# A gated attention and experts block on one core: the last shared up product behind the experts, and a fourth batch summed by ACT and PE

## Chip, cores and metric

The kernel runs on one core of a Trainium2 chip, in one launch. The metric is the device time of that launch in microseconds (us). Before the change it is 378.82 us, the median of three runs (376.96 to 379.21).

## What is computed

The input x has 8 batches of 128 tokens with 256 numbers each. First comes gated cross attention, then a mixture of experts with a shared expert:

```python
x = x + tanh(g_xattn) * cross_attention(layernorm(x), ctx, mask)      # 16 heads of 8
# the second part, on xn = layernorm(x), 1024 tokens x 256
probs = softmax(xn @ gate_w.T)                     # 64 experts
topk_w, topk_idx = top_k(probs, 6)                 # weights divided by their sum
h = silu(xn @ w1[e].T)                             # 176 inner, each expert on its own tokens
routed_out = sum over the 6 experts of topk_w * (h @ w2[e].T)
g, u = split(xn @ shared_gate_up.T)                # 352 inner each
shared_out = (silu(g) * u) @ shared_down.T
x = x + tanh(g_ffn) * (routed_out + shared_out)
```

All of it is in float32.

## The kernel before

Each engine has its own program, and they meet at semaphores: `wait_ge` waits until a semaphore has reached a count, `then_inc` counts it up. The order of the work is written out by hand.

The first half of the time is attention, step by step over 128 pairs of batch and head. Behind it each token row, its six experts and its place are written by POOL into a table `slots` in DRAM, sorted by expert (the dispatch, line 619).

**The shared expert.** Its inner width of 352 is cut into three blocks of 128, 128 and 96, the tokens into two halves of 512, so there are six up products j = 0 to 5; j = 2 and j = 5 have the block of 96. `shared_up(j)` on PE (line 1184) makes the gate and the up part in two PSUM banks, 3 and 4 for even j, 5 and 6 for odd j (`up_bank`). `shared_tanh(j)` on ACT (line 746) takes a tanh of the gate part, and `shared_hidden(j)` on DVE (lines 914 and 915) makes the hidden rows `s_h` of that block; the semaphore `sh_done` counts them. Products 0 to 2 stand among the last attention work, 3 to 5 behind it, between the small products that count the tokens of each expert and plan the tiles (lines 1299 to 1305):

```python
            shared_up(4)
            make_plan(0)
            shared_up(5)
            pe.wait_ge(lim_done, 1)
            pe.wait_ge(sh_done, 2 * SC - 1)     # SC is 3: hidden 0 to 4 are made
```

`shared_down(b)` (line 1190) multiplies the hidden rows of batch b with the down weights, three matmuls of 128 x 256; batches 0 to 3 need hidden 0 to 2, batches 4 to 7 need hidden 3 to 5.

**The experts** go in 33 pairs of tiles: 32 pairs of experts, and one pair for two overfull ones. `experts(engine, stages)` runs a list of stages over the pairs with a lead each. On PE these are `transpose_rows` (two pairs ahead, line 1324), `first_product` (one ahead, lines 1336 and 1340, into bank 3 or 4) and `second_product` (lines 1354 and 1355). ACT copies the transposed rows into `xe` (line 798), takes a tanh (805) and copies the result into `y_sb` (812); DVE makes the hidden rows `hs` (1089, 1092) and the index of each result row (1063 to 1068); SP loads rows (482) and weights (469); POOL scatters the results with an indirect DMA into `routed` in DRAM (656).

**The end.** When all scatters have landed, SP loads for each batch b its six result rows per token, `y6[:, b]` (line 532), in the order of b. Two paths add them to `x_sb`, with the weights `ww` that DVE makes (1005 to 1008):

- DVE (batches 0, 2, 4, 6, 7): `shared_add(b)` (line 920) adds the down product from PSUM, and then six operations of 128 x 256 add weight times row (line 1123). `DOWN_ON_DVE` says how many down products must be done before each add.
- ACT with PE (batches 1, 3, 5, `ON_PE`): PE leaves the down product in PSUM and adds x by an identity matmul (line 1195); ACT scales the six rows (842) and counts `weighted`; PE adds them by six identity matmuls (1392) and counts `summed`; ACT copies the sum into `x_sb` (816, `take_sum`). ACT takes the sum of a batch after it has scaled the next one.

SP stores the batches in the order of b, each when it is made (line 535; `mixed_by` says by which path).

Of the kernel before, what the change touches and what calls it, by code (L numbers as in the profile page):

```python
# [5 lines left out]
def build_gated_block(nc, x, ctx_in, mask, g_xattn, g_ffn, wq, bq, wk, bk, wv, bv, gate, w_pair, w_main, w_tail, sgu, sd, out):  # L6
# [22 lines left out]
    SC = sd.shape[1]  # L29
# [15 lines left out]
    with es:  # L45
# [3 lines left out]
        def sem(name):  # L49
            return es.enter_context(nc.semaphore(name))  # L50
# [107 lines left out]
        def ps(name, banks):  # L158
# [50 lines left out]
        sg_ready, sth_done, sh_done, sdn_ready = [sem(n) for n in (  # L209
            "sg_ready", "sth_done", "sh_done", "sdn_ready")]  # L210
# [100 lines left out]
        def experts(eng, stages, over_values=None):  # L311
            for n in range(-max(L_ROWS, L_LOAD), PAIRS):
                if n == PAIRS - 1 - L_LOAD and over_values:
                    over_values()
                for lead, f in stages:
                    if 0 <= n + lead < PAIRS:
                        f(Pair(n + lead))
# [14 lines left out]
            return w_sb2[:, slot, i * WE + W1:(i + 1) * WE]  # L332

        def up_bank(j):
            return 3 + 2 * (j % 2)

        def down_bank(b):
            number, half = {0: (1, 0), 2: (1, 1), 4: (2, 0), 6: (2, 1), 7: (4, 0), 1: (7, 0), 3: (6, 0), 5: (0, 0)}[b]
            return bank[number][:, half * T:half * T + T]

        DOWN_ON_DVE = {0: 2, 2: 2, 4: 4, 6: 4, 7: 5}

        def expert_of(e, i, over):
            return over[i] if e.over() else e.tile(i)
# [1 line left out]
        def first(e, n):  # L346
            return e.v < n

        ON_PE = (1, 3, 5)

        def mixed_by(b):
            side = b in ON_PE
            return mixed[side], sum((b2 in ON_PE) == side for b2 in range(b + 1))

# [345 lines left out]
        def _(act):  # L700
# [40 lines left out]
            def shared_tanh(j):  # L741
                act.wait_ge(sg_ready, j + 1)
                if j >= 2:
                    act.wait_ge(sh_done, j - 1)
                n_p = S_PART[j % SC]
                act.activation(s_th[0:n_p, j % 2, :], bank[up_bank(j)][0:n_p, :], ACT.Tanh, scale=0.5).then_inc(sth_done, 1)
# [3 lines left out]
            for a in range(STEPS + 2):  # L750
                if a in blanks_at:
                    n = 4 * blanks_at[a]
# [24 lines left out]
                if gq is not None:  # L777
                    b, g = divmod(gq, 4)
# [35 lines left out]
            def take_sum(n):  # L814
                act.wait_ge(summed, n + 1)
                act.activation(x_sb[:, ON_PE[n], :], down_bank(ON_PE[n]), ACT.Copy).then_inc(mixed[1], 1)

            for j in range(2, 2 * SC):
                shared_tanh(j)
            experts(act, [(L_X, take_x), (L_S1, tanh), (0, take_y)])  # L820
            act.wait_ge(plan_done, 1)
            n_over = act.value_load(plan[0:1, 2 * NOV:2 * NOV + 1], min_val=0, max_val=NOV)
            for r in range(4):
# [14 lines left out]
            act.wait_ge(weights_done, 1)  # L838
            for n, b in enumerate(ON_PE):
                act.wait_ge(y6_in[b], 16)  # L840
# [3 lines left out]
                if n:  # L844
                    take_sum(n - 1)
            take_sum(len(ON_PE) - 1)


        @block.vector
        def _(dve):  # L850
            n = [0]

            def link(ins):
                n[0] += 1
                ins.then_inc(dv, 1)
                dve.wait_ge(dv, n[0])
# [52 lines left out]
            def shared_hidden(j):  # L909
                nb, c = divmod(j, SC)  # L910
                n_p = S_PART[c]
                g_ps, u_ps = bank[up_bank(j)][0:n_p, :], bank[up_bank(j) + 1][0:n_p, :]
                dve.wait_ge(sth_done, j + 1)
                link(dve.scalar_tensor_tensor(s_gg[0:n_p, j % 2, :], s_th[0:n_p, j % 2, :], 1.0, g_ps, ALU.add, ALU.mult))
                dve.scalar_tensor_tensor(s_h[0:n_p, c, nb * 512:(nb + 1) * 512], s_gg[0:n_p, j % 2, :], tg[0:n_p, 2:3], u_ps,  # L915
                                         ALU.mult, ALU.mult).then_inc(sh_done, 1)

            def shared_add(b):
                dve.wait_ge(sdn_ready, DOWN_ON_DVE[b])
                dve.tensor_tensor(x_sb[:, b, :], x_sb[:, b, :], down_bank(b), ALU.add).then_inc(acc_done, 1)  # L920
# [10 lines left out]
            for a in range(STEPS + 2):  # L931
# [39 lines left out]
                if a < NA:  # L971
                    dve.wait_ge(a_done, a + 1)
                    b, h = divmod(a, H)
# [4 lines left out]
                b, phase = divmod(a - BACK - 1, 16)  # L978
                if a == LAST_BACK + 1:
                    b, phase = B - 1, 0  # L980
# [65 lines left out]
                c = dve.value_load(plan[0:1, NOV + i:NOV + i + 1], min_val=0, max_val=B)  # L1046
                last = find(i, c * E + e)
            last.then_inc(over_at, 1)
            for j in range(4, 2 * SC):
                shared_hidden(j)  # L1050

            over_e, over_lim = [], []

# [40 lines left out]
                last.then_inc(hs_done, 1)  # L1094

            experts(dve, [(L_S1, hidden), (L_X, indices)], load_plan)
            n_over = dve.value_load(plan[0:1, 2 * NOV:2 * NOV + 1], min_val=0, max_val=NOV)
            for r in range(4):
                dve.wait_ge(y_out[r], 16 * ((TILES - r + 3) // 4))
# [14 lines left out]
            weights()  # L1114
            for b in DOWN_ON_DVE:
                shared_add(b)
            dve.wait_ge(weights_done, 1)
            dve.wait_ge(acc_done, B - len(ON_PE))
            for b in range(B):
# [11 lines left out]
        def _(pe):  # L1131
# [41 lines left out]
            def shared_up(j):  # L1173
                nb, c = divmod(j, SC)
                pe.wait_ge(xt_done, 4 * (nb + 1))
                if j == 0:
                    pe.wait_ge(ld_shared, 32)
                    pe.wait_ge(exp_done, NP)
                    pe.wait_ge(os_done, NG)
                if j >= 2:  # L1180
                    pe.wait_ge(sh_done, j - 1)
                for half in range(2):
                    for k in range(TC):
                        last = mm(bank[up_bank(j) + half][0:S_PART[c], :], sgu_sb[:, k, half, c, 0:S_PART[c]],  # L1184
                                  xt[:, k, nb * 512:(nb + 1) * 512], start=(k == 0), stop=(k == TC - 1))
                last.then_inc(sg_ready, 1)

            def shared_down(b):
                for c in range(SC):
                    last = mm(down_bank(b), s_h[0:S_PART[c], c, b * P:(b + 1) * P], sd_sb[0:S_PART[c], c, :],  # L1190
                              start=(c == 0), stop=(c == SC - 1 and b not in ON_PE))
                if b not in ON_PE:
                    last.then_inc(sdn_ready, 1)
                else:
                    mm(down_bank(b), ident[:, :], x_sb[:, b, :], start=False, stop=False)
# [9 lines left out]
            for a in range(STEPS):  # L1205
                if a < NA:
                    b, h = divmod(a, H)
# [17 lines left out]
                if p is not None:  # L1225
                    b, h = divmod(2 * p, H)
# [11 lines left out]
                if gq is not None:  # L1238
                    b, g = divmod(gq, 4)
# [69 lines left out]
            begins(0)  # L1309
            shared_up(4)  # L1310
            make_plan(0)
            shared_up(5)
            pe.wait_ge(lim_done, 1)
            pe.wait_ge(sh_done, 2 * SC - 1)

            def transpose_rows(e):
                r = e.r % RR
# [9 lines left out]
            def first_product(e):  # L1327
                slot = e.r % WR
                pe.wait_ge(w_in[slot], 16 * (e.use(WR) + 1) + (48 if e.over() else 0))
                pe.wait_ge(xe_done, e.v + 1)  # L1330
                if not first(e, 2):
                    pe.wait_ge(hs_done, e.v - 1)
                h = bank[3 + e.r % 2]
                for i in range(2):
                    for k in range(TC):
                        mm(h[:, i * P:(i + 1) * P], w_inner(slot, i, k), xe[:, e.r % 2, i * TC + k, :],  # L1336
                           start=(k == 0), stop=(k == TC - 1))
                for k in range(TC):
                    for i in range(2):
                        last = mm(h[64 * i:64 * i + 64, 2 * P:3 * P], w_inner(slot, i, k, True), xe[:, e.r % 2, i * TC + k, :],  # L1340
                                  start=(k == 0), stop=(k == TC - 1))
                last.then_inc(s1, 1)

            def second_product(e):
                slot = e.r % WR
                pe.wait_ge(hs_done, e.v + 1)
                if first(e, 1):
                    pe.wait_ge(sh_done, 2 * SC)
                elif first(e, 2):
                    pe.wait_ge(plan_done, 1)  # L1350
                else:
                    pe.wait_ge(y_done, e.tile(0) - 2)
                for i in range(2):
                    mm(y_bank(e, i), hs[:, e.r % 2, i * P:(i + 1) * P], w_outer(slot, i), start=True, stop=False)  # L1354
                    mm(y_bank(e, i), hs[:, e.r % 2, (2 + i) * P:(3 + i) * P], w_outer(slot, i, True),  # L1355
                       start=False, stop=True).then_inc(s2, 1)

            experts(pe, [(L_X, transpose_rows), (L_S1, first_product), (0, second_product)])
            pe.wait_ge(plan_done, 1)
            pe.wait_ge(y_done, E)  # L1360
            for b in DOWN_ON_DVE:
                shared_down(b)
            shared_down(ON_PE[0])
            n_over = pe.value_load(plan[0:1, 2 * NOV:2 * NOV + 1], min_val=0, max_val=NOV)
            pe.wait_ge(y_done, TILES)
            pe.sem_inc(v_s2, 1)
# [72 lines left out]
```

## Time and profile before

| | us |
|---|---|
| median of three runs | 378.82 |
| lowest, highest | 376.96, 379.21 |
| profiled execution, its own time | 379.08 |
| its span, first to last instruction | 377.2 |
| PE busy (matmuls) | 323.7 (86%) |
| DVE busy | 235.5 (62%) |
| POOL busy | 189.4 (50%) |
| ACT busy | 163.8 (43%) |

The times of the rows below are microseconds from the start of the span. The profiled execution took 1.88 us more than its span, and 0.26 more than the median. PE stands for the matmuls, DVE for the vector engine, ACT for the scalar engine, POOL for GpSimd, SP for the engine that only issues DMAs here. The granted clock of PE has two levels, 2.4 GHz (shown as 1.00) and 1.2 GHz (0.50).

### The profile page before, as it was taken

The page shows a single profiled execution, that of the slowest core. Times are in us where ns is not written, and L with a number is a line of the kernel's source. Part 1 is how long each engine was busy: PE and PEld are TensorE (multiplying, and loading weights), DVE is VectorE, ACT ScalarE, POOL GpSimd, SP SyncE. Part 2 cuts the span into 40 slices and gives each one's busy share as a digit, 9 for nine tenths or more (in the row PEclk, how much of TensorE's full clock was granted, in tenths as well). Part 3 has the DMA queues.
Part 4 walks back from the last instruction along what each step waited for, and adds up shares of the span by engine and source line. Part 5 has one row for each costly group of instructions (what it writes and reads, how often), then busy time and mean ns, then how long its engine had stood idle before and what let it go on. Part 6 is the DMA issues. An engine that isn't in the chain of part 4 may idle for free.

```text
span 377.2 us, 6768 instructions
## 1 busy us (share of the span) xinstructions
PE 323.7 (86%) x2211; PEld 232.3 (62%) x2211; DVE 235.5 (62%) x670; ACT 163.8 (43%) x283; POOL 189.4 (50%) x241
## 2 busy tenths in 40 slices
PE   3048799498799999989797979999999999999964
PEld 1036466355465656545443368888888888888853
DVE  5757978376678787763478475554544554553476
ACT  5001176164555656666510134454544444443062
POOL 7875113015167878687467325545454545455100
PEclk9999999889999999998998999999999999999989
DMA  4899997637441628987862439999999544511595
GB/s 138 271 283 279 275 328 253 189 134 226 156 161 35 194 56 263 409 349 264 316 245 109 126 109 301 310 324 316 327 316 303 165 142 103 145 44 49 187 417 188
DMA packets 41714, 83.03 MB, mean 220 GB/s; under 512 B 6519, under 2 KB 31104, under 8 KB 40648
## 3 DMA queue, kind: packets, MB, share of 16 engines
q1 hardware_dynamic: 24720, 55.99, 45.9%
q10 hardware_dynamic: 11392, 13.46, 11.3%
q0 software_dynamic: 5568, 13.16, 9.1%
q8 instruction: 18, 0.29, 0.3%
q14 instruction: 16, 0.13, 0.1%
HBM read 54.03 MB, written 30.65 MB: 225 GB/s over the span
## 4 chain that ended last, share of the span: by engine, by line
PE 59%; DMA 13%; DVE 12%; SPq 5%; POOL 4%; issue 4%; ACT 1%; ACTq 1%; DVEq 1%; POOLq 0%
PE score L1336 8%; PE b L1216 6%; PE score L1340 5%; DVE mx L976 5%; PE b L1250 5%; PE score L1354 4%; PE b L1354 4%; PE score L1234 4%; PE score L1184 4%; PE b L1324 4%; DMA q_st<-q_parts 4%; PE score L1355 4%; PE b L1355 4%; DMA y<-routed 3%; SPq L427 2%
## 5 line engine op out<-in xcount | busy, mean ns | idle before, releaser
L976 DVE TENSOR_REDUCE mx<-b 128x2 f32<-128x512 f32 x128 | 82.7, 684 | 29.4 <-PE b L1216 29.2
L656 POOL DMA_INDIRECT routed<-y_sb,s_idx x66 | 64.2, 972 | 66.0 <-DVE s_idx L1068 40.3
L788 ACT ACTIVATE probs<-score 128x1024 f32<-128x1024 f32 x64 | 65.2, 1023 | 50.9 <-PE score L1234 50.9
L1216 PE MATMUL b<-k_st,q_st 126*128 126x256 f32 x256 | 60.2, 337 | 21.9 <-DMA q_st<-q_parts 16.6
L1216 PEld LDWEIGHTS b<-k_st,q_st 126*128 126x128 f32 x256 | 41.7, 200 | 45.8 <-DMA q_st<-q_parts 17.2
L619 POOL DMA_INDIRECT slots<-xn,slot_u x48 | 48.6, 1012 | 20.6 <-issue 18.4
L1089 DVE SCALAR_TENSOR_TENSOR hs<-th,score 128x256 f32<-128x256 f32 x33 | 13.9, 421 | 48.8 <-ACT th L805 46.3
L1234 PE MATMUL score<-q_st,k_st 128*128 128x512 f32 x128 | 42.7, 419 | 1.2 <-DMA q_st<-nm 1.2
L1250 PE MATMUL b<-probs,v_pad 128*32 128x256 f32 x512 | 35.6, 398 | 0.9 <-ACT o_sb L782 0.9
L1336 PE MATMUL score<-xe,w_sb 128*128 128x128 f32 x264 | 34.9, 275 | 0.3 <-ACT xe L798 0.3
L1336 PEld LDWEIGHTS score<-xe,w_sb 128*128 128x128 f32 x264 | 32.2, 192 | 0.6 <-issue 0.5
L805 ACT ACTIVATE th<-score 128x384 f32<-128x384 f32 x33 | 16.2, 490 | 29.2 <-PE score L1340 29.0
L1250 PEld LDWEIGHTS b<-probs,v_pad 128*32 128x32 f32 x512 | 13.7, 111 | 19.0 <-issue 10.6
L1234 PEld LDWEIGHTS score<-q_st,k_st 128*128 128x128 f32 x128 | 20.8, 199 | 3.0 <-DMA q_st<-nm 1.6
L1340 PE MATMUL score<-xe,w_sb 128*64 128x128 f32 x264 | 21.7, 285 | 0.0
L1354 PE MATMUL b<-w_sb,hs 128*128 128x256 f32 x66 | 21.3, 404 | 0.0
L1354 PE MATMUL score<-w_sb,hs 128*128 128x256 f32 x66 | 21.3, 404 | 0.0
L1324 PE MATMUL b<-ident,rows 128*128 128x128 f32 x132 | 19.7, 273 | 1.7 <-DVE s_h L915 1.7
L798 ACT ACTIVATE xe<-b 128x512 f32<-128x512 f32 x33 | 19.6, 597 | 3.1 <-PE b L1324 1.7
L812 ACT ACTIVATE y_sb<-b 128x256 f32<-128x256 f32 x33 | 12.6, 383 | 19.0 <-PE b L1355 12.7
L602 POOL TENSOR_TENSOR low<-full,high 128x512 fp32r<-128x512 f32 x6 | 7.7, 1281 | 26.0 <-ACT high L717 26.0
L812 ACT ACTIVATE y_sb<-score 128x256 f32<-128x256 f32 x33 | 12.7, 383 | 17.2 <-PE score L1355 13.2
(176 smaller groups left out, 529.1 us busy)
## 6 DMA issues: line engine op xcount, KB each, us to landing
w_sb<-in_w_pair SPq DMA_DIRECT2D x32, 736.0 KB, 6.6
slots<-prod ACTq DMA_DIRECT2D x16, 536.0 KB, 5.3
rows<-slots SPq DMA_DIRECT2D x32, 268.0 KB, 4.6
y<-routed SPq DMA_DIRECT2D x8, 768.0 KB, 8.8
k_st<-k_parts SPq DMA_DIRECT2D x32, 128.0 KB
q_st<-q_parts SPq DMA_DIRECT2D x24, 128.0 KB
k_parts<-high SPq DMA_DIRECT2D x8, 256.0 KB, 3.4
routed<-y_sb,s_idx POOLq DMA_INDIRECT x66
```

What stands on the lines that cost most here:

```text
L619: pool.indirect_dma_start(out=slots, out_offset=bass.IndirectOffsetOnAxis(ap=slot_u[:, b, k:k + 1], axis=0), in_=xn[:, b, :], in_offset=No ...
L656: pool.indirect_dma_start(out=routed, out_offset=bass.IndirectOffsetOnAxis(ap=s_idx[:, at:at + 1], axis=0), in_=y_sb[:, y_ring(e, i), :], ...
L788: act.activation(probs[:, p % 4, 0:1024], score[p % 2][:, :], ACT.Exp, scale=1.0 / ROOT).then_inc(exp_done, 1)
L976: dve.tensor_reduce(mx[:, b % 2, :, h % 2 * HP + h // 2], bank[a_bank[a]].rearrange("p (c s) -> p c s", c=TC), AX.X, ALU.max).then_inc(max ...
L1216: last = mm(bank[a_bank[a]][:, c * T:(c + 1) * T], q_st[b % 3][0:AROWS, h % 2 * HP + h // 2, c * P:(c + 1) * P], k_st[b % 3][0:AROWS, h // ...
L1234: last = mm(score[p % 2][:, c * 2 * T:(c + 1) * 2 * T].rearrange("p (u t) -> p u t", u=2), k_st[b % 3][:, h // 2, c * P:(c + 1) * P], head ...
L1250: last = mm(bank[6][32 * i:32 * i + 32, 0:T], v_pad[:, b % 2, c, 4 * g + i, :], pr[:, i % 2, c, :], start=(c == 0), stop=(c == TC - 1))
L1324: last = tr(bank[7 * (e.r % 2)][:, at:at + P], rows[:, r, i, k * P:(k + 1) * P], ident[:, :])
L1336: mm(h[:, i * P:(i + 1) * P], w_inner(slot, i, k), xe[:, e.r % 2, i * TC + k, :], start=(k == 0), stop=(k == TC - 1))
L1340: last = mm(h[64 * i:64 * i + 64, 2 * P:3 * P], w_inner(slot, i, k, True), xe[:, e.r % 2, i * TC + k, :], start=(k == 0), stop=(k == TC - 1))
L1354: mm(y_bank(e, i), hs[:, e.r % 2, i * P:(i + 1) * P], w_outer(slot, i), start=True, stop=False)
L1355: mm(y_bank(e, i), hs[:, e.r % 2, (2 + i) * P:(3 + i) * P], w_outer(slot, i, True), start=False, stop=True).then_inc(s2, 1)
```

## The change

Two things are moved. The up product 5 leaves its place in front of the experts and stands behind their last product on PE, with its tanh and its hidden rows behind the experts' stages on ACT and DVE; it goes into banks 3 and 4, where the experts' first products were. And batch 7 leaves DVE for ACT with PE. With these come new waits: the first two first products of the experts wait for hidden 0 to 4, the transposes no longer do, and the down products of batches 4 and 6 wait for hidden 5. The order of the down products becomes 1, 0, 2, then 4, 6, then 3, 5, 7.

```diff
         def up_bank(j):
-            return 3 + 2 * (j % 2)
+            return 3 + 2 * (j % 2) if j < 2 * SC - 1 else 3
...
-        DOWN_ON_DVE = {0: 2, 2: 2, 4: 4, 6: 4, 7: 5}
+        DOWN_ON_DVE = {0: 2, 2: 2, 4: 4, 6: 4}
...
-        ON_PE = (1, 3, 5)
+        ON_PE = (1, 3, 5, 7)
...
-            for j in range(2, 2 * SC):
+            for j in range(2, 2 * SC - 1):
                 shared_tanh(j)
             experts(act, [(L_X, take_x), (L_S1, tanh), (0, take_y)])
+            shared_tanh(2 * SC - 1)
...
-            for j in range(4, 2 * SC):
-                shared_hidden(j)
+            shared_hidden(4)
...
             experts(dve, [(L_S1, hidden), (L_X, indices)], load_plan)
+            shared_hidden(2 * SC - 1)
...
             make_plan(0)
-            shared_up(5)
             pe.wait_ge(lim_done, 1)
-            pe.wait_ge(sh_done, 2 * SC - 1)
...
                 if not first(e, 2):
                     pe.wait_ge(hs_done, e.v - 1)
+                else:
+                    pe.wait_ge(sh_done, 2 * SC - 1)
...
                 if first(e, 1):
-                    pe.wait_ge(sh_done, 2 * SC)
+                    pe.wait_ge(sh_done, 2 * SC - 2)
...
             pe.wait_ge(plan_done, 1)
+            shared_up(2 * SC - 1)
             pe.wait_ge(y_done, E)
-            for b in DOWN_ON_DVE:
+            shared_down(ON_PE[0])
+            for n, b in enumerate(DOWN_ON_DVE):
+                if n == 2:
+                    pe.wait_ge(sh_done, 2 * SC)
                 shared_down(b)
-            shared_down(ON_PE[0])
```

How this moves instructions is seen in each engine's order. On PE at the start of the experts (`ctx_sb` holds the normed tokens there, `sgu_sb` the shared up weights), before:

```order
L1303 MATMUL score<-t_in,iota_p 1x47
L1304 MATMUL score<-t_c,ones_f 1x47
L1305 MATMUL score<-extra,ones_f 1x1
L1184 MATMUL score<-ctx_sb,sgu_sb 96x512 x2
L1184 MATMUL b<-ctx_sb,sgu_sb 96x512 x2
L1324 MATMUL b<-ident,rows 128x128 x8
L1336 MATMUL score<-xe,w_sb 128x128 x4
```

and of the changed kernel:

```order
L1304 MATMUL score<-t_in,iota_p 1x47
L1305 MATMUL score<-t_c,ones_f 1x47
L1306 MATMUL score<-extra,ones_f 1x1
L1323 MATMUL b<-ident,rows 128x128 x8
L1337 MATMUL score<-xe,w_sb 128x128 x4
```

The four matmuls of product 5 (two PE instructions each in the trace) are gone between the planning products and the transposes.

On PE behind the experts, before (the down products with `sd_sb`, the identity products on `x_sb`, the sums of `y6`; each row names the PSUM tensor it writes, `score0` holds banks 2 and 3, `score1` banks 4 and 5):

```order
L1190 MATMUL b1<-sd_sb,s_h 128x256 x6
L1190 MATMUL score0<-sd_sb,s_h 128x256 x6
L1190 MATMUL score1<-sd_sb,s_h 128x256 x3
L1190 MATMUL b7<-sd_sb,s_h 128x256 x3
L1195 MATMUL b7<-x_sb,ident 128x256
...
L1392 MATMUL b7<-y6,ident 128x256 x6
L1392 MATMUL b6<-y6,ident 128x256 x6
L1392 MATMUL b0<-y6,ident 128x256 x6
```

and of the changed kernel:

```order
L1185 MATMUL score0<-ctx_sb,sgu_sb 96x512 x2
L1185 MATMUL score1<-ctx_sb,sgu_sb 96x512 x2
L1191 MATMUL b7<-sd_sb,s_h 128x256 x3
L1196 MATMUL b7<-x_sb,ident 128x256
L1191 MATMUL b1<-sd_sb,s_h 128x256 x6
L1191 MATMUL score0<-sd_sb,s_h 128x256 x6
...
L1191 MATMUL score1<-sd_sb,s_h 128x256 x3
L1196 MATMUL score1<-x_sb,ident 128x256
L1396 MATMUL b7<-y6,ident 128x256 x6
L1396 MATMUL b6<-y6,ident 128x256 x6
L1396 MATMUL b0<-y6,ident 128x256 x6
L1396 MATMUL score1<-y6,ident 128x256 x6
```

Product 5 stands in front of all down products, batch 1's down product in front of the others, and batch 7 has its down product, identity product and sum at the end.

On ACT at the end, with the semaphores it waits for (`y6_in5` is the load of batch 5), before:

```order
L842 ACTIVATE y<-y,ww 128x256 [waits y6_in3]
L842 ACTIVATE y<-y,ww 128x256 x5
L816 ACTIVATE x_sb<-b 128x256 [waits summed]
L842 ACTIVATE y<-y,ww 128x256 [waits y6_in5]
L842 ACTIVATE y<-y,ww 128x256 x5
L816 ACTIVATE x_sb<-b 128x256 [waits summed] x2
```

and of the changed kernel:

```order
L843 ACTIVATE y<-y,ww 128x256 [waits y6_in5]
L843 ACTIVATE y<-y,ww 128x256 x5
L816 ACTIVATE x_sb<-b 128x256 [waits summed]
L843 ACTIVATE y<-y,ww 128x256 [waits y6_in7]
L843 ACTIVATE y<-y,ww 128x256 x5
L816 ACTIVATE x_sb<-b 128x256 [waits summed]
L816 ACTIVATE x_sb<-score 128x256 [waits summed]
```

Six scalings and one copy for batch 7 stand at the end of ACT's row; DVE's row ends with batch 6.

## Rows read from the trace of the kernel before

**Rows 1.** Timeline of PE, 213 to 222 us: start, duration, line, operation, [idle before]

```profile
213.87 1.96 PE L1184 MATMUL score<-ctx_sb,sgu_sb 128*96 128x512 f32 x4
215.66 1.88 PE L1184 MATMUL b<-ctx_sb,sgu_sb 128*96 128x512 f32 x4
219.20 1.06 PE L1324 MATMUL b<-ident,rows 128*128 128x128 f32 x8 [1.66 <-DVE s_h L915]
220.61 1.13 PE L1336 MATMUL score<-xe,w_sb 128*128 128x128 f32 x8 [0.34 <-ACT xe L798]
```

**Rows 2.** Timelines of DVE and ACT in the same stretch

```profile
218.35 0.75 DVE L915 SCALAR_TENSOR_TENSOR s_h<-mask_bc,tg,score 128x512 f32<-128x512 f32 x1
219.02 0.68 DVE L914 SCALAR_TENSOR_TENSOR mask_bc<-s_th,score 96x512 f32<-96x512 f32 x1
219.73 0.74 DVE L915 SCALAR_TENSOR_TENSOR s_h<-mask_bc,tg,b 96x512 f32<-96x512 f32 x1
219.87 1.08 ACT L798 ACTIVATE xe<-b 128x512 f32<-128x512 f32 x2 [1.70 <-PE b L1324]
```

**Rows 3.** Line 482 (row loads), issues of 213 to 216 us, with time to landing

```profile
L482 SPq DMA_DIRECT2D rows<-slots x4: 384/472/1632, 213.1 to 215.7; - x4
...
DMA to landing us min/median/max: 3.4/3.6/3.8
```

**Rows 4.** Stretch of the experts: length, busy time of each engine, granted clock, DMA share, GB/s

```profile
core 0: us, PE busy (x) PEld busy (x) DVE busy (x) ACT busy (x) POOL busy (x), PEclk, DMA share, GB/s
226.00:346.00 120.00, 120.00 (x872) 102.92 (x871) 62.61 (x280) 56.81 (x125) 60.90 (x63) 1.00 0.69 223
```

**Rows 5.** Timeline of PE, 346 to 373 us

```profile
346.53 2.76 PE L1190 MATMUL b<-sd_sb,s_h 128*128 128x256 f32 x12
349.13 4.06 PE L1190 MATMUL score<-sd_sb,s_h 128*128 128x256 f32 x18
...
354.32 0.59 PE L1195 MATMUL b<-x_sb,ident 128*128 128x256 f32 x2
354.75 1.46 PE L1190 MATMUL b<-sd_sb,s_h 128*128 128x256 f32 x6
...
357.78 0.59 PE L1195 MATMUL b<-x_sb,ident 128*128 128x256 f32 x2
361.91 7.13 PE L1392 MATMUL b<-y,ident 128*128 128x256 f32 x24 [3.53 <-ACT y L842]
369.43 2.86 PE L1392 MATMUL b<-y,ident 128*128 128x256 f32 x12 [0.39 <-ACT y L842]
```

**Rows 6.** Timeline of ACT, 359 to 373 us

```profile
359.35 2.50 ACT L842 ACTIVATE y<-y,ww 128x256 f32<-128x256 f32 x6 [12.23 <-DMA y<-routed]
...
366.49 0.38 ACT L816 ACTIVATE x_sb<-b 128x256 f32<-128x256 f32 x1 [0.86 <-PE b L1392]
366.87 2.50 ACT L842 ACTIVATE y<-y,ww 128x256 f32<-128x256 f32 x6
...
372.32 0.38 ACT L816 ACTIVATE x_sb<-b 128x256 f32<-128x256 f32 x1 [2.68 <-PE b L1392]
```

**Rows 7.** Timeline of DVE, 356 to 375 us

```profile
357.01 3.09 DVE L1123 SCALAR_TENSOR_TENSOR x_sb<-y,ww,x_sb 128x256 f32<-128x256 f32 x6 [1.89 <-DMA y<-routed]
361.24 3.09 DVE L1123 SCALAR_TENSOR_TENSOR x_sb<-y,ww,x_sb 128x256 f32<-128x256 f32 x6 [1.13 <-DMA y<-routed]
...
368.75 6.09 DVE L1123 SCALAR_TENSOR_TENSOR x_sb<-y,ww,x_sb 128x256 f32<-128x256 f32 x12 [0.67 <-DMA y<-routed]
```

**Rows 8.** Line 532, the load of batch 7 alone, with time to landing

```profile
L532 SPq DMA_DIRECT2D y<-routed x1: 441/441/441, 357.1 to 357.1; - x1
...
DMA to landing us min/median/max: 14.0/14.0/14.0
```

**Rows 9.** Timeline of POOL, 347 to 350 us: the last scatters but one

```profile
347.46 0.98 POOL L656 DMA_INDIRECT routed<-y_sb,s_idx  x1 [1.12 <-ACT y_sb L812]
348.75 0.97 POOL L656 DMA_INDIRECT routed<-y_sb,s_idx  x1 [0.30 <-issue]
```

**Rows 10.** Four stretches, columns as in rows 4

```profile
101.40:104.10 2.70, 0.01 (x1) 0.00 (x0) 1.32 (x4) 0.02 (x1) 0.28 (x1) 1.00 0.44 131
104.10:107.50 3.40, 3.23 (x28) 2.06 (x28) 3.04 (x5) 1.89 (x3) 2.11 (x2) 1.00 0.74 211
358.40:361.90 3.50, 0.00 (x0) 0.00 (x0) 2.22 (x6) 2.50 (x6) 0.00 (x0) 1.00 1.01 414
362.50:365.80 3.30, 3.30 (x9) 2.61 (x8) 2.48 (x6) 2.51 (x6) 0.00 (x0) 0.50 1.00 417
```

## The prediction

> **What bounds the kernel now.** I read the page first: PE is busy 86% of the span, so I looked for the places where PE waits and asked what ends each wait. Three views answer that: the timelines of PE and DVE around the start of the experts' stage, the timelines of PE, ACT, DVE and POOL in the last 35 us, and the stretches with the granted clock.
>
> Start of the experts. PE runs the last shared up product (number 5) from 213.87 to 217.54, then stands still until 219.20, and what releases it is the shared hidden of product 4 on DVE, which began at 218.35 and took 0.75 [rows 1, 2]. Only then do the transposes of the first two pairs run. ACT copies them, and the first expert product starts at 220.61 [rows 1].
>
> The stage itself. From 226 to 346 us PE is busy 120.00 of 120.00 us at clock 1.00 [rows 4]. Nothing else can be late there; what starts the stage earlier ends it earlier by as much.
>
> The end. PE finishes its shared down products at 358.37 (357.78 + 0.59), waits 3.53 us for the first batch that ACT has scaled, and sums batches 1, 3 and 5 [rows 5]. DVE adds batches 0, 2, 4, 6 and 7, and is idle 1.89, 1.13 and 0.67 us before batches 0, 2 and 6, always for the load of the routed rows [rows 7]. So the loads pace both engines. The last load (batch 7) is issued at 357.1 and lands 14.0 us later, at 371.1 [rows 8]. DVE is then busy with batch 6, takes batch 7 right behind it, and ends at 368.75 + 6.09 = 374.84. ACT with PE is done with batch 5 at 372.32 + 0.38 = 372.70 [rows 6]. The end of the kernel hangs on DVE's batch 7.
>
> **Front: product 5 is taken away, and one wait is split.** The transposes now wait for their rows alone. The first four row loads are issued from 213.1 on, one right behind the other, and land 3.4 to 3.8 us after issue [rows 3]: the first near 217.0, the second near 217.4. Eight transposes took 1.06 and ACT's copy started at 219.87, 0.67 after the first of them [rows 1, 2], so both pairs are through by about 218.6. The first expert product still waits for hidden 4, which DVE ends at 218.35 + 0.75 = 219.10; its place in DVE's row does not move. So that product starts near 219.2 instead of 220.61: **-1.41 us**. Behind hidden 4, DVE loses hidden 5 (219.02 to 220.47, [rows 2]), which stood in front of its index work; that work moves up by as much and does not become the wait. If the second row load were late, the product would start late by that, at most until 220.6, where it is now; ACT's tanh 5 leaves with product 5 and held nobody.
>
> **Front: the clock.** The removed product was also what kept PE working. Now PE has small planning products until 213.87, then nothing until 217.0, about 1 us of transposes, and nothing until 219.2. What such a stretch does: after PE's idle 358.4 to 361.9, the granted clock was 0.50 (the 1.2 GHz level) from 362.5 to 365.8; after the idle 101.4 to 104.1 it stayed at 1.00 [rows 10]. The price at half clock: batch 1's sum began at 361.91 and ACT could take it at 366.49, 4.58 us, where batch 5's went from 369.43 to 372.32, 2.89 us [rows 5, 6]: 1.69 us lost. So the bounds are 0 (clock held, as after 104.1) and 1.69 (all of the low stretch falls on expert products). Idle of 3.1 and again 0.9 us is nearer to the 3.53 case, but part of a low stretch could pass while PE transposes or waits until 219.2 anyway: I take **+1.0 us**.
>
> The Trainium skill ("TensorE: Matmul & The Clock Gate", section "HAM oscillation — how this bites in real kernels") says that PE falls back to half rate when it waits between bursts of matmuls, so that the next burst starts cold, and gives that as a rule against leaving PE without work. The row at 362.5 agrees, the row at 104.1 does not [rows 10]. By the rule the whole 1.69 would be paid; by the row at 104.1, nothing. The result by the rule is the second rival.
>
> **Tail: product 5 is added to PE.** In the time line of before, PE is through with the experts at 346.53 [rows 5]. Then follow product 5, 3.67 us [rows 1], and eight down products, of which batch 7's now also gets the identity product on x, 0.43 (a pair of 0.59, next start 0.43 later: 354.32 to 354.75). PE is free at 358.37 + 3.67 + 0.43 = 362.47, and batch 1 is scaled at 359.35 + 2.50 = 361.85 [rows 6]: 0.6 us late. But PE no longer idles before it, so that sum should take 2.89 and end near 365.4, before the 366.49 of now. It costs nothing; without the cover of the loads, which arrive only every 3.8 us for this pair of engines, it would cost the 0.6.
>
> On DVE, hidden 5 (1.45 us after a tanh) ends near 352.4, where DVE waits for the scatters anyway. The adds of batches 4 and 6 wait for PE's down products behind it, at 346.53 + 3.67 + 1.73 + 4 x 1.30 = 357.1 (1.30 each from 346.53 to 349.13 for two, 1.73 with the identity, [rows 5]), so batch 0 starts near 358.0 instead of 357.01 and ends near 361.1. Batch 2 started at 361.24, behind its load, after 1.13 us of idle [rows 7]: that idle hides it. Product 5's tanh on ACT stands before its wait for the scatters and hides there too. **0.**
>
> **Tail: batch 7 goes from DVE to ACT with PE.** DVE now ends with batch 6, at 368.75 + 3.09 = 371.84. Batch 7 lands at 371.10 as before, because the loads' issue waits for the same scatters. From landing, ACT scales six rows, PE sums them and ACT copies the sum out. Batch 5 shows that chain with nothing else in its way: 366.87 to 372.70, 5.83 us [rows 6]. DVE needed 374.84 - 371.10 = 3.74 us for the same, with the rest of batch 6 in it. So batch 7 is done at 371.15 + 5.83 = 376.98, **+2.14 us**. The bounds: if the clock stays up and the pieces overlap no better, the least is 2.50 + 2.86 + 0.38 = 5.74, so +2.05; if PE is at half clock for this sum, 1.69 more. Before it PE would idle from 372.3 to 373.7, 1.4 us, where an idle of 2.70 left the clock up [rows 10]; I take 2.14. The last store hangs behind it as it did.
>
> **Sum.** -1.41 + 1.0 + 0 + 2.14 = **+1.73 us**. The profiled execution took 379.08 us (span 377.2 and 1.88 around it), so by itself it gives 380.8. It lies 0.26 above the median of 378.82; on the median the forecast is 380.55, said as **380.6 us**. A measurement of this kernel tells about 1% (3.8 us) from no change, so this is a loss that would hardly show: the front gains about what the clock leaves of it, and the moved batch costs more.
>
> **Rivals**, all on the median.
> 1. The clock stays at 1.00 at the experts' start. For: the row at 104.1. Against: the longer gap here. -1.41 + 2.14 = +0.73: 379.5.
> 2. The clock is low for as many of the first products as it was for batch 1's sum. For: 362.5 to 365.8 [rows 10]. Against: the transposes in between. +0.73 + 1.69 = +2.42: 381.2. This is also what the page on TensorE in the Trainium skill would make of it.
> 3. Clearly slower: rival 2, and the clock is also low when PE sums batch 7, at the very end where nothing hides it. It decides if the idle of 1.4 us before it is enough to bring the clock down. For: PE works only in bursts there. Against: the row at 104.1, after more idle. +2.42 + 1.69 = +4.11: 382.9, just over 1%.
> 4. Not slower: POOL's last scatters come through without the stall they have now. POOL idles 1.12 us before the scatter at 347.46 where the next one idles 0.30 [rows 9], although both results wait in their buffers; all loads follow those scatters. If 0.82 goes and the clock holds, 0.73 - 0.82 = -0.09: 378.7. Against: POOL's own instructions do not change, and the stall may well belong to them.
> 5. The change does not do what it says: the first product starts no earlier because the second row load or ACT's copy is late. The gain goes, the batch still costs: +2.14: 381.0.
>
> **How the numbers follow.** Forecast, with a clock cost between 0.4 and 1.5: 0.55, by itself 379.9 to 381.1. Rivals 1 to 5: 0.13, 0.15, 0.07, 0.07, 0.03. The runs of before lie between 376.96 and 379.21, and I add some of that at both ends: the range 378.0 to 383.0 takes in the forecast and the rivals with their bounds. More than 1% faster means under 375.0; no case reaches it, and even the whole front gain alone would be 377.4; 0.02 for what no row shows. More than 1% slower means over 382.6: rival 3 and a little of rival 2, 0.10. The rest, 0.88, is within 1%.
>
> **What would show it.** Right: the first expert product starts near 219.2 (1.4 us earlier), with the clock at 0.50 in a part of the 4 us behind it; PE has no gap of 3.5 us before batch 1's sum, and the clock is 1.00 there; DVE ends some 3 us before the kernel; the chain ends with ACT's six scalings of batch 7, PE's sum and ACT's copy, 5.8 us behind the landing. Wrong: DVE or a load of the routed rows ends the chain, the first product stays at 220.6, or the end of the experts moves up by the whole 1.4 us with no low clock.

## The result and the profile after the change

| | before | after |
|---|---|---|
| median of four runs, us | 379.01 | 383.79 |
| lowest, highest | 376.96, 379.44 | 381.88, 386.49 |
| profiled execution, own time | 379.08 | 382.45 |
| its span | 377.2 | 380.6 |

The changed kernel takes 1.0139 times as long as before, with a 95% interval of 1.008 to 1.0197: slower by 5.3 us (3.0 to 7.5); the two medians lie 4.8 us apart. Some executions of a kernel run slower than the rest of it, and every ratio and interval here compares the fast runs alone. The prediction had 380.6 us, a range up to 383.0, and 0.88 for a difference within 1%.

Runs of this kernel spread by some us, and the profiles show one place where they do: the end of the planning products lies at 213.9 us in the execution before and at 212.7 in the one after, although the change touches nothing ahead of it. So the stages are counted from there: from the end of the last planning product to the end of the span is 163.25 us before and 167.88 after, 4.63 more.

The front. This is PE in the changed kernel, as in [rows 1]; product 5 is gone from between the first row and the second:

```profile
212.54 0.19 PE L1306 MATMUL score<-extra,ones_f 64*1 64x1 f32 x2
216.65 1.79 PE L1323 MATMUL b<-ident,rows 128*128 128x128 f32 x8 [3.92 <-DMA rows<-slots]
218.23 1.91 PE L1337 MATMUL score<-xe,w_sb 128*128 128x128 f32 x8
220.08 0.83 PE L1341 MATMUL score<-xe,w_sb 128*64 128x128 f32 x8
220.84 0.66 PE L1323 MATMUL b<-ident,rows 128*128 128x128 f32 x4
```

The transposes now wait for the row loads, and the first product starts 5.51 us behind the planning products (218.23 - 212.73) instead of 6.67 (220.61 - 213.94). But it takes 1.91 us where it took 1.13, and the transposes 1.79 for 1.06. The stretches of the changed kernel, with the granted clock as the third number from the end (columns as in [rows 4]), say why:

```profile
212.70:216.60 3.90, 0.03 (x2) 0.00 (x0) 0.75 (x6) 0.38 (x1) 0.00 (x0) 1.00 0.56 174
217.10:220.40 3.30, 3.30 (x18) 2.82 (x18) 2.21 (x10) 1.19 (x2) 1.95 (x2) 0.50 0.57 193
220.50:224.00 3.50, 3.50 (x33) 2.93 (x30) 2.30 (x10) 1.58 (x3) 0.00 (x0) 1.00 0.38 89
371.30:373.20 1.90, 0.00 (x0) 0.00 (x0) 0.00 (x0) 1.90 (x6) 0.00 (x0) 1.00 0.03 10
374.10:377.40 3.30, 3.30 (x9) 2.61 (x8) 0.00 (x0) 0.00 (x0) 0.00 (x0) 0.50 0.24 79
```

PE idles 3.9 us, then works at half clock until 220.4. From the first product to the third transposes it needs 2.60 us instead of 1.65. Of the 1.16 us that the front won, 0.95 is given back.

The end. PE, and then ACT, in the changed kernel, as in [rows 5, 6]:

```profile
345.11 3.60 PE L1185 MATMUL score<-ctx_sb,sgu_sb 128*96 128x512 f32 x8
...
360.23 0.59 PE L1196 MATMUL score<-x_sb,ident 128*128 128x256 f32 x2
360.66 2.75 PE L1396 MATMUL b<-y,ident 128*128 128x256 f32 x12
364.64 2.86 PE L1396 MATMUL b<-y,ident 128*128 128x256 f32 x12 [1.23 <-ACT y L843]
368.41 2.86 PE L1396 MATMUL b<-y,ident 128*128 128x256 f32 x12 [0.91 <-ACT y L843]
373.30 4.54 PE L1396 MATMUL score<-y,ident 128*128 128x256 f32 x12 [2.03 <-ACT y L843]
```

```profile
370.74 2.50 ACT L843 ACTIVATE y<-y,ww 128x256 f32<-128x256 f32 x6 [2.12 <-DMA y<-routed]
373.15 0.36 ACT L816 ACTIVATE x_sb<-b 128x256 f32<-128x256 f32 x1
377.88 0.38 ACT L816 ACTIVATE x_sb<-score 128x256 f32<-128x256 f32 x1 [4.37 <-PE score L1396]
```

Product 5 stands behind the experts, PE is through with its down products at 360.66 and sums batch 1 with no idle before it. Then it waits 1.23, 0.91 and 2.03 us, and the last sum takes 4.54 us where the others take 2.75 to 2.86: the clock is 0.50 there. The chain of waits, in order of time, has just these pieces at the end:

```profile
354.51 16.21 DMA y<-routed
370.72 0.02 issue
370.74 2.51 ACT y L843 x6
373.25 0.04 issue
373.30 4.56 PE score L1396 x12
377.85 0.02 issue
377.88 0.38 ACT x_sb L816
```

And DVE, as in [rows 7], is done early, at 368.04 + 3.09 = 371.13:

```profile
368.04 3.09 DVE L1124 SCALAR_TENSOR_TENSOR x_sb<-y,ww,x_sb 128x256 f32<-128x256 f32 x6 [0.98 <-DMA y<-routed]
```

The load of batch 7 takes 16.2 us from issue to landing. In [rows 8] it was 14.0, but there it was issued later, 4.72 us behind the first of the eight loads instead of 3.53. Counted from the experts' last product, the first of the loads is issued at the same time (5.86 us before, 5.87 after), but the last lands at 25.61 instead of 24.57. In the trace a load lands in sixteen parts. Before, the last two parts of batch 7's load landed 24.54 and 24.57 us behind the experts; after, fifteen parts were there at 23.27, and the sixteenth came at 25.61. From batch 2 on, every load of the changed kernel has such a late part, 1.2 us behind the others at first. The late parts begin behind a 16 KB fetch of instructions at 356.64, among the loads. The DMA queues of 356 to 358 us (packets, MB, share of the 16 DMA engines):

```profile
q1 hardware_dynamic: 153, 0.84, 101.9%
q8 instruction: 1, 0.02, 3.1%
```

Before, that fetch began at 353.03, ahead of the loads, whose first packet began at 353.38. From 352.9 to 353.2 us it is the only packet:

```profile
q8 instruction: 1, 0.02, 22.3%
```

### The profile page after: what moved, and what is told of

It reads as the page before. It is cut to its first block, busy times and chain, and to the rows that moved or that the text cites. A ratio compares the mean times of both kernels' runs of the same rounds, so it can differ in the third digit from the quotient of the medians.

```text
span 380.6 us, 6795 instructions
## 1 busy us (share of the span) xinstructions
PE 327.0 (86%) x2225; PEld 236.6 (62%) x2225; DVE 233.0 (61%) x663; ACT 165.6 (44%) x290; POOL 189.0 (50%) x241
## 3 DMA queue, kind: packets, MB, share of 16 engines
HBM read 54.03 MB, written 30.65 MB: 222 GB/s over the span
## 4 chain that ended last, share of the span: by engine, by line
PE 55%; DMA 15%; DVE 11%; POOL 6%; issue 6%; SPq 5%; ACT 1%; ACTq 1%; POOLq 0%; DVEq 0%
PE score L1337 8%; DVE mx L977 5%; PE score L1341 5%; PE b L1217 5%; PE b L1251 5%; PE score L1355 4%; PE b L1355 4%; PE score L1235 4%; DMA y<-routed 4%; PE b L1323 4%; PE score L1356 4%; PE b L1356 4%; POOL slots L619 3%; DMA mask_bc<-in_mask 2%; DMA q_st<-q_parts 2%
## 5 line engine op out<-in xcount | busy, mean ns | idle before, releaser
L1337 PE MATMUL score<-xe,w_sb 128*128 128x128 f32 x264 | 35.7, 279 | 0.0
L1337 PEld LDWEIGHTS score<-xe,w_sb 128*128 128x128 f32 x264 | 33.0, 196 | 0.1
L805 ACT ACTIVATE th<-score 128x384 f32<-128x384 f32 x33 | 16.2, 492 | 25.9 <-PE score L1341 25.0
L1323 PE MATMUL b<-ident,rows 128*128 128x128 f32 x132 | 20.5, 279 | 3.9 <-DMA rows<-slots 3.9
L1323 PEld LDWEIGHTS b<-ident,rows 128*128 128x128 f32 x132 | 16.5, 143 | 7.5 <-issue 4.2
```

The source lines that it names most:

```text
L1323: last = tr(bank[7 * (e.r % 2)][:, at:at + P], rows[:, r, i, k * P:(k + 1) * P], ident[:, :])
```

## The experiments

The theory, from the two profiles: the front gains about 1.2 us and half clock takes most of it back; at the end batch 7 costs 2.1 us by its longer path, 1.0 by the late part of the last load, and 1.7 by a sum at half clock. The rivals: that product 5 at the end is what costs, that the half clock has another cause than PE's idle, that the late part has another cause than the fetch, and that the first profile was a chance.

One table for all of them, each from one profile. The first two columns are the steps at the front. The next three count from the end of the experts' last product (346.53 before, 345.11 after, where PE's next instruction starts); the first of them is the start of the instruction fetch. The sum is what lies between the planning products and the end of the span. From the third transposes to the experts' last product it is 124.28 us in every kernel, so that stage plays no part.

| kernel | planning to first product | to third transposes | fetch | last load lands | end of span | PE's sum of batch 7 | sum |
|---|---|---|---|---|---|---|---|
| before | 6.67 | 1.65 | 6.5 | 24.57 | 30.65 | - | 163.25 |
| after | 5.51 | 2.60 | 11.5 | 25.61 | 35.49 | 4.54 | 167.88 |
| product 5 alone | 5.32 | 3.03 | 13.0 | 25.49 | 31.44 | - | 164.07 |
| batch 7 alone | 6.69 | 1.65 | 5.2 | 25.47 | 33.67 | 2.86 | 166.29 |
| after, front filled | 5.32 | 1.65 | 3.8 | 24.13 | 32.33 | 2.86 | 163.58 |
| after, end filled | 5.60 | 2.60 | 11.8 | 25.53 | 33.74 | 2.86 | 166.22 |
| after, longer program | 9.36 | 2.72 | -0.1 | 23.50 | 31.78 | 2.86 | 168.14 |
| product 5, front filled | 5.31 | 1.65 | 3.7 | 23.95 | 30.37 | - | 161.61 |
| the same, 6 for 5 | 5.32 | 1.65 | 3.6 | 24.14 | 30.79 | - | 162.03 |
| after, again | 5.78 | 2.76 | 11.9 | 25.88 | 35.76 | 4.54 | 168.57 |

**Product 5 alone.** The changed kernel with batch 7 on DVE:

```diff
-        DOWN_ON_DVE = {0: 2, 2: 2, 4: 4, 6: 4}
+        DOWN_ON_DVE = {0: 2, 2: 2, 4: 4, 6: 4, 7: 5}
-        ON_PE = (1, 3, 5, 7)
+        ON_PE = (1, 3, 5)
```

> Product 5 is moved, batch 7 stays on DVE. Theory (the front gains 1.4 us less what the half clock takes, about 1.0; the loss sits in batch 7's longer path and the half clock of its sum): between 0.5 us faster and 1.0 us slower than before; DVE's batch 7 ends the chain, about 28.5 to 29.2 us behind the experts' last product. Rival (product 5 itself makes the end late, since PE is through with its down products 4 us later): 2.5 us slower or more, and the chain ends through PE's down products.

Measured: 1.0056 times before, 1.0013 to 1.0098. By the profile the sum is 0.82 longer. DVE's batch 7 ends the chain, 29.1 us behind the experts. The measured 2.1 us (0.5 to 3.8) lies beyond the 1.0 that I expected at most, and its interval takes in the rival's 2.5; the medians of all runs, 381.04 and 380.72, lie only 0.3 us apart. So the times alone do not settle it. The chain does: it does not run through PE's down products, which are done long before. By the profile, what is lost here is the half clock at the front (3.03 for 1.65) and the late part of the loads (25.49).

**Batch 7 alone.** The kernel before, with the opposite of that edit:

```diff
-        DOWN_ON_DVE = {0: 2, 2: 2, 4: 4, 6: 4, 7: 5}
+        DOWN_ON_DVE = {0: 2, 2: 2, 4: 4, 6: 4}
-        ON_PE = (1, 3, 5)
+        ON_PE = (1, 3, 5, 7)
```

> Batch 7 goes to ACT with PE, product 5 stays in front. Theory: the first expert product starts as before; the end is 2.1 us later, and up to 3.9 if PE's sum of batch 7 runs at half clock behind its idle; 2.1 to 3.9 us slower than before. Rival (the moved product costs, not the batch): within 1 us of before.

Measured: 1.0056 times before, 1.0018 to 1.0093, that is 2.1 us (0.7 to 3.5): the low end of the theory, without half clock. The medians of all runs say the same (382.70 and 380.72). So batch 7 alone is a loss, product 5 alone a smaller or doubtful one, and neither alone is the whole. In this profile the last scatter was slow, and the loads were issued 2.1 us later than before (7.96 us behind the experts), so its sum of 166.29 is not to be taken for the cost of the edit. From the landing of batch 7 to the end of ACT's copy it took 5.85 us, the longer path as forecast.

**The front filled.** The changed kernel, with matmuls in the idle stretch whose result is used by nobody:

```diff
             make_plan(0)
+            pe.wait_ge(sh_done, 4)
+            for _ in range(8):
+                mm(bank[6][:, 0:T], ident[:, :], xt[:, 0, 0:T], start=True, stop=True)
```

> The changed kernel, with eight more matmuls of 128x256 on PE between the planning products and the first transposes (their result is used by nobody). Theory (the low clock at the experts' start comes from PE's idle there): clock 1.00 from the first product on, first product to third transposes 1.7 us instead of 2.6, and the whole about 1 us faster than the changed kernel, 3 to 4 us over before; up to 1 us more if PE's instruction fetch moves out of the loads. Rival (the low clock has another cause): as slow as the changed kernel, 4.8 us over before.

Measured: 1.0009 times before, 0.9973 to 1.0045: within the noise (-1.0 to 1.7 us) all of the loss is gone, more than the 1 to 2 us that I expected; in the profile 0.33 of the 4.63 is left. PE at the front of this kernel:

```profile
213.44 3.72 PE L1315 MATMUL b<-ctx_sb,ident 128*128 128x256 f32 x16
217.00 1.04 PE L1326 MATMUL b<-ident,rows 128*128 128x128 f32 x8
218.84 1.13 PE L1340 MATMUL score<-xe,w_sb 128*128 128x128 f32 x8 [0.80 <-ACT xe L798]
```

Transposes and first product are back to 1.04 and 1.13 us. So the idle was the cause of the half clock at the front, and it cost 0.95. The rest came from the end: the eight matmuls lengthen PE's program, the fetch falls at 3.8 us behind the experts, before the loads, and the last load lands at 24.13. Then the last sum follows after less idle, at full clock:

```profile
367.56 2.86 PE L1399 MATMUL b<-y,ident 128*128 128x256 f32 x12 [0.91 <-ACT y L843]
371.47 2.86 PE L1399 MATMUL score<-y,ident 128*128 128x256 f32 x12 [1.05 <-ACT y L843]
```

I had counted the half clock of the last sum as a loss of its own. Here it came with the late load, which is what stretched PE's idle from 1.05 to 2.03 us.

**The end filled.** The changed kernel, with four such matmuls ahead of the last sum:

```diff
             for n, b in enumerate(ON_PE):
+                for _ in range(4 if n == 3 else 0):
+                    mm(bank[3][:, 0:T], ident[:, :], y6[:, ON_PE[0], 0, :], start=True, stop=True)
                 pe.wait_ge(weighted, n + 1)
```

> The changed kernel, with four more matmuls of 128x256 on PE between the sums of batches 5 and 7 (their result is used by nobody). Theory: PE's sum of batch 7 takes 2.9 us at clock 1.00 instead of 4.5 at half, so 1.7 us faster than the changed kernel, about 3 us over before. Rival (the clock falls anyway, or the sum is late for another reason): no change against the changed kernel, 4.8 us over before.

Measured: 1.0057 times before, 1.0008 to 1.0105, 2.2 us over before. PE at the end:

```profile
370.52 1.89 PE L1395 MATMUL score<-y,ident 128*128 128x256 f32 x8
372.58 2.86 PE L1398 MATMUL score<-y,ident 128*128 128x256 f32 x12 [0.17 <-ACT y L843]
```

The sum takes 2.86 instead of 4.54, although the last load is as late as in the changed kernel. In the profile the end lies 1.75 us earlier (33.74 for 35.49), as the theory had it. The intervals of the two kernels overlap, so the times alone would not have told them apart.

**A longer program.** The changed kernel, with 60 counts of a semaphore that nobody waits for, in PE's idle stretch at the front:

```diff
             make_plan(0)
+            for _ in range(60):
+                pe.sem_inc(pe_steps, 1)
```

> The changed kernel with 60 more semaphore counts on PE between the planning products and the first transposes, where PE is idle; they make PE's program longer and nothing else. Theory (the 16 KB fetch of PE's program, which fell 11.5 us behind the experts' last product, among the loads of the routed rows, makes one of the 16 DMA engines late in every load behind it): the fetch moves to 3 to 6 us behind the experts' last product, all 16 parts of a load land within 0.2 us again, the last load lands 24.0 to 24.6 us behind the experts' last product instead of 25.6, and the end comes about 1 us earlier than in the changed kernel. Rival (one DMA engine is late for another reason, as the stores): the last part of the last load is still 2 us behind the others.

Measured: 1.0166 times before, 1.0102 to 1.023. The end shows what I wanted: the fetch falls at the experts' last product, the last load lands 23.50 us behind it with its last two parts within 0.09 us, and from that product to the end of the span it is 31.78 us instead of 35.49. In the changed kernel the fetch fell among the loads; here, from 351.2 to 351.6 us, it is the only packet:

```profile
q8 instruction: 1, 0.02, 18.6%
```

The edit makes PE's program longer, and it starts the experts later; their stage and the order of the work stay. The fetch went further than the 3 to 6 us that I expected, and the end gained more than the 1 us, since the full clock of the last sum (2.86) came with it. The whole is slow all the same, by the probe itself: the 60 counts took 0.15 us each, and the transposes came late:

```profile
222.66 1.94 PE L1326 MATMUL b<-ident,rows 128*128 128x128 f32 x8 [7.54 <-issue]
```

That adds 3.9 us at the front (9.36 for 5.51), and the half clock there remains (2.72). The end gains 3.7.

This run also shows that the kernel before is not undisturbed. Of the sixteen parts of its last load six came at 24.21 to 24.57 us, where here all sixteen were there at 23.50. So the 1.04 us by which the changed kernel's load is later is counted from a load that was itself 1.07 later than this one. Why, no run shows.

**Product 5 moved, front filled, batch 7 on DVE.** The two edits above in one kernel:

> Product 5 moved, batch 7 on DVE, and eight more matmuls in front of the first transposes whose result nobody uses. Theory: the front gains 1.35 us (planning products to the experts' last product 131.25 us instead of 132.6) and the end is as before (30.6 us): 1.3 us faster than before. Rival (the end loses with product 5 in it): 0.5 us faster or less.

Measured: 0.9948 times before, 0.9909 to 0.9987: 2.0 us faster (0.5 to 3.5). The front is at 131.24 us from planning to the experts' last product for 132.60 before; the end at 30.37 for 30.65. This is the first part of the change with its two side costs taken off, and it is faster than the kernel before and than the changed one.

**Batch 6 for batch 5.** The same, with batches 1, 3 and 6 summed by ACT and PE, and the PSUM places of 5 and 6 exchanged:

```diff
-        DOWN_ON_DVE = {0: 2, 2: 2, 4: 4, 6: 4, 7: 5}
+        DOWN_ON_DVE = {0: 2, 2: 2, 4: 4, 5: 4, 7: 5}
-        ON_PE = (1, 3, 5)
+        ON_PE = (1, 3, 6)
```

> As the one before, but ACT and PE sum batches 1, 3 and 6, and DVE adds 0, 2, 4, 5 and 7. Theory: ACT and PE end near 28.0 us behind the experts' last product, DVE near 27.7 instead of 28.3; 0.3 us faster than the one before, 1.6 us faster than before. Rival (DVE's five batches set the end in any order): as the one before.

Measured: 0.9978 times before, 0.9929 to 1.0027. This could not be told from before, and not from the one above. In the profile both engines end as expected, ACT at 27.91 and DVE at 27.47, but the span ends 0.4 us later than above, not earlier: two batches become ready together, SP issues their stores one behind the other, 0.37 us apart (at 373.48 and 373.85), and the end follows the second. PE's last sum of this kernel ran at full clock behind a longer idle than the changed kernel's 2.03 us:

```profile
370.17 2.86 PE L1399 MATMUL b<-y,ident 128*128 128x256 f32 x12 [2.79 <-ACT y L843]
```

**The changed kernel again**, beside these:

> The changed kernel again, beside the others. Theory: the planning products to the experts' last product 132.4 us, the last load late by 1 us on one DMA engine, 3 to 5 us slower than before; PE's sum of batch 7 at half clock in some executions and not in others. Rival (the first profile was a chance): within 1 us of before.

Measured: 1.0129 times before, 1.0061 to 1.0197. So the first profile was no chance: the same half clock at the front and in the last sum, and the same late part of the loads (25.88). If some executions escape the half clock of the last sum, two profiles do not tell. PE at the end:

```profile
367.34 2.86 PE L1396 MATMUL b<-y,ident 128*128 128x256 f32 x12 [0.93 <-ACT y L843]
372.43 4.54 PE L1396 MATMUL score<-y,ident 128*128 128x256 f32 x12 [2.23 <-ACT y L843]
```

## Why the prediction was wrong

The direction and the place were right, the size was not: +1.73 us forecast, 4.63 in the profile, about 5 measured. Step by step:

- *The front, -1.41 us.* It came to 1.16 in the changed kernel and 1.35 where the clock held (6.67 less 5.32). The transposes at half clock, 1.79 us, pushed the first product back a little. The mechanism was right.
- *The clock at the front, +1.0.* It was 0.95. The filled front shows the cause: half clock behind PE's idle, and only a part of the low stretch on expert products. That the size came out so near is in part luck: it was a choice between 0 and 1.69, and in the other profiles with this front it was 0.95 to 1.38. The Trainium skill ("TensorE: Matmul & The Clock Gate", section "HAM oscillation — how this bites in real kernels") says that a long enough wait between bursts of matmuls brings PE back to half rate, so that the next burst starts cold. The 3.9 us of idle with clock 0.50 behind it agree; the page's condition on the length of the wait was left out of the prediction, so the row at 104.1 does not speak against the page.
- *Product 5 at the end, 0.* No chain of these profiles runs through its work: DVE's wait for the down products of batches 4 and 6 ended at 355.67, and PE needed no idle before batch 1's sum. With product 5 there and the fetch ahead of the loads, the end was at 30.37 for 30.65. Its work cost nothing, as forecast; its instructions cost in another way, below.

```profile
355.67 0.75 DVE L921 TENSOR_TENSOR x_sb<-x_sb,score 128x256 f32<-128x256 f32 x2 [1.84 <-PE score L1191]
```

- *"Batch 7 lands at 371.10 as before, because the loads' issue waits for the same scatters."* This is the step that failed. The issue was as before; the landing was 1.04 us later. The prediction asked what starts the loads, and not what else would fall among them. With product 5 moved, PE has 16 instructions fewer ahead of the experts' end (8 matmuls and 8 weight loads in the trace), and the fetch of its program that began 6.5 us behind the experts' last product now begins at 11.5, among the loads. That this length moves the fetch is seen in the two kernels with a longer program: 3.8 with eight more matmuls, -0.1 with 60 more counts.
- *"Before it PE would idle from 372.3 to 373.7, 1.4 us, where an idle of 2.70 left the clock up [rows 10]; I take 2.14."* This failed with it. The late load made the idle 2.03 us, the clock fell, and the sum took 4.54 for 2.86: +1.68. The bound was in the text and I gave the case 0.07, together with the front at its worst.
- *Batch 7's path, +2.14.* From landing to the end of the span the changed kernel needs 9.88 us (35.49 less 25.61), before it was 6.08: 3.80 more, of which 1.68 is the clock, so 2.12 the path. Right.

Together: -1.16 + 0.95 + 1.04 + 1.68 + 2.12 = 4.63, the whole difference of the two profiles. The range ended at 383.0 because it left out this pair, a later load and the half clock that came with it. Rival 3 had the half clock at the very end, as an independent mishap. In these runs it came with the late load, in both profiles of the changed kernel, and went when the load was earlier or PE was kept busy. It need not follow from every idle of that length: behind 2.79 us in the kernel with batch 6 for 5 the clock stayed up.

Rival 4 is out: POOL's idle of 1.12 us before the last scatters but two is in the profile after as well:

```profile
346.05 0.98 POOL L656 DMA_INDIRECT routed<-y_sb,s_idx  x1 [1.12 <-ACT y_sb L812]
```

What stays open: why the one late part grows from 1.2 us in batch 2 to 2.3 in batch 7. The stores begin in that stretch, but no run was made without them. They do not do it alone: the five changed kernels with an early fetch store there too, and in batch 7 their last part is at most 0.12 us behind the one before it.

## What to carry to other kernels

Work taken off PE ahead of a stage that PE paces can lower its clock: look at how long the engine will stand idle, and price the work behind it at half clock. And code that is moved shifts where each later block of the engine's program is fetched; if that falls among transfers on which the end hangs, count a late part of every transfer behind it. Two losses that come with one another are one case in the range, not two small chances.

## What was not expected of the hardware

- One fetch of 16 KB of PE's program takes about 1 us of one of the 16 DMA engines, and every later load of a row of loads then lands 1.0 to 1.2 us late in one of its sixteen parts, the last one up to 2.6. This was so in the four profiles with the fetch at 11.5 to 13.0 us behind the experts' last product, and in none of the five changed ones with it at -0.1 to 5.2. The Trainium skill ("Runtime: NRT & Kernel Launch", section "Instruction fetch mechanics") says that the sequencer fetches its program in blocks of 16 KiB by a DMA queue of its own, and that this is mostly hidden. The size agrees with the trace of PE's queue; a second instruction queue there (q14) moves 8 KB at a time. The fetch was hidden from PE here, which did not wait, but not from the loads.
- Idle of 2.03 and 2.23 us before the last sum was followed by half clock, idle of 1.05 and 1.12 was not, and neither was the 2.79 before the last sum of the kernel with batch 6 for 5, nor the 2.70 of [rows 10]. The idle time alone does not tell.
- A count of a semaphore by PE's sequencer took 0.15 us when 60 stood in a row.
- The kernel before ran between 375.13 and 385.59 us in 34 runs. A difference of 1% needs many runs here, or profiles counted from a common point.
